# One-hots of a gather-and-sum kernel compare an operand in PSUM, and three groups are gathered before the main stage

**Trace summary.** One profiled execution on the slowest core, in us unless ns is written; L12 is line 12 of the kernel. 1 busy time (PEld: TensorE's weight loads), 2 busy tenths in 40 slices (PEclk: granted clock), 3 DMA queues, 4 the chain that ended last, 5 costly groups with the idle time before them and its releaser, 6 DMA issues. The chain is left out here.

```text
span 3204.9 us, 61858 instructions
## 1 busy us (share of the span) xinstructions
PE 2353.8 (73%) x15568; PEld 1901.2 (59%) x15569; DVE 1804.5 (56%) x3920; ACT 1465.7 (46%) x2676; POOL 2190.4 (68%) x2064
## 2 busy tenths in 40 slices
PE   4944666766767767777777777777748999898995
PEld 3723445555555556565665656656637777777774
DVE  6843444555555666677677777777769332322332
ACT  2512233333344444445555656666635554444442
POOL 0027777777777777777777777776706777777775
PEclk9967777778787887889789888988969999999998
DMA  5625555555555555556655666565532445454443
GB/s 171 197 79 151 151 157 156 162 170 149 175 169 164 176 165 170 171 178 174 183 172 177 184 176 185 169 180 173 159 98 5 76 78 81 77 80 80 78 79 46
DMA packets 231877, 450.52 MB, mean 141 GB/s; under 512 B 55819, under 2 KB 148783, under 8 KB 230770
## 3 DMA queue, kind: packets, MB, share of 16 engines
q0 software_dynamic: 114816, 265.53, 35.5%
q1 hardware_dynamic: 76616, 140.14, 13.5%
q10 hardware_dynamic: 39924, 38.86, 3.7%
HBM read 376.74 MB, written 69.01 MB: 139 GB/s over the span
## 5 line engine op out<-in xcount | busy, mean ns | idle before, releaser
L975 POOL DMA_INDIRECT m_rows<-table,src_col x1568 | 1600.9, 1021 | 541.9 <-issue 506.1
L1361 PE MATMUL m_A<-m_msg,m_by_edge 128*128 128x260 f32 x3920 | 1187.3, 467 | 264.7 <-issue 210.4
L1361 PEld LDWEIGHTS m_A<-m_msg,m_by_edge 128*128 128x128 f32 x3920 | 899.4, 236 | 462.6 <-issue 279.9
L1215 ACT ACTIVATE m_apart<-m_drow,nid 128x1024 bf16 x297 | 341.0, 1148 | 766.3 <-SPq L943 692.5
L1051 DVE TENSOR_TENSOR m_msg<-m_rows,m_A 128x2048 f32<-128x2048 f32 (+1 forms) x294 | 568.1, 1932 | 115.4 <-issue 108.9
L1347 PEld LDWEIGHTS m_E<-m_look_parts,m_by_node 128*128 128x128 bf16 x7104 | 233.0, 97 | 332.8 <-issue 296.4
L1347 PE MATMUL m_E<-m_look_parts,m_by_node 128*128 x7104 | 246.9, 167 | 245.9 <-ACT m_by_node L1218 245.1
L1569 POOL DMA_INDIRECT out<-x_con,x_to_i x206 | 329.2, 1598 | 111.3 <-issue 75.8
L1027 DVE TENSOR_TENSOR m_z<-m_E,m_rows 128x64 f32<-128x64 f32 x295 | 66.0, 224 | 572.0 <-PE m_E L1347 418.9
L1218 ACT ACTIVATE m_by_node<-m_apart,m_one 128x1024 bf16<-128x1024 bf16 x297 | 340.9, 1148 | 9.7
L1011 DVE SCALAR_TENSOR_TENSOR m_by_edge<-dst_col,m_less_base,row 128x1024 f32<-128x1024 f32 (+1 forms) x295 | 325.4, 1103 | 0.6 <-issue 0.4
(11 more groups left out here) (245 smaller groups left out, 2192.7 us busy)
## 6 DMA issues: line engine op xcount, KB each, us to landing
m_drow<-edges SPq DMA_DIRECT2D x196, 512.0 KB
m_rows<-table,src_col POOLq DMA_INDIRECT x1568
table<-f_rowbuf SPq DMA_DIRECT2D x14, 924.0 KB, 5.0
ydram<-m_y ACTq DMA_DIRECT2D x49, 264.0 KB
m_xb<-in_x ACTq DMA_DIRECT2D x48, 256.0 KB
out<-m_x ACTq DMA_DIRECT2D x48, 256.0 KB
f_xin<-in_x SPq DMA_DIRECT2D x13, 896.0 KB, 6.9
x_w<-in_L_ffn_expert_w SPq DMA_DIRECT2D x18, 256.0 KB, 5.5
```

The source lines that it names most:

```text
L975: nc.gpsimd.indirect_dma_start(rows[:, g % RING, j, :], None, table, bass.IndirectOffsetOnAxis(ap=K.src_col[:, g, j:j + 1], axis=0)).then_ ...
L1215: a.activation(apart[i][:, :], drow[:, bass.ds(g % RING, 1), :].rearrange("p a n -> p (a n)"), ACT.Abs, bias=K.nid[:, bass.ds(b, 1)], scal ...
L1361: m = t.matmul(psA[i][:, 0:MSG], by_edge[i][:, j, :], msg[i][:, j, :], start=(j == tiles[0]), stop=(j == tiles[-1]))
```

**Starting point.**

| what | before |
|---|---|
| median of 3 runs | 3205.76 us |
| profiled execution, and its span in the profile | 3206.61 us, 3204.9 us |
| granted TensorE clock, mean | 0.859 |
| busy: PE, DVE, ACT, POOL | 2353.8, 1804.5, 1465.7, 2190.4 us |
| indirect gathers L975, all 1568 | 1600.9 us busy, 1021 ns each, 541.9 us idle before them |
| one-hot by edge L1011, 1024 elements | 1280 ns |
| one-hot by edge L1011, 512 elements | 747 ns |
| messages L1051, 2048 elements | 2288 ns |
| product into PSUM L1044, 32 elements | 202 ns |
| addition of block sums L1071, 260 elements, one operand in PSUM | 418 ns |

**Reference program.**

```python
def gnn(feat, dist, W, w_att_src, w_att_dst, src, dst):     # feat = layernorm(x), n = 12500
    ft = (feat @ W).reshape(n, 4, 64)
    e_src = jnp.sum(ft * w_att_src, axis=-1, keepdims=True)
    e_dst = jnp.sum(ft * w_att_dst, axis=-1, keepdims=True)
    e = e_src[src] + e_dst[dst]
    e = jnp.where(e >= 0, e, 0.2 * e)
    ex = jnp.exp(e - segment_max(e, dst, n)[dst])
    a = ex / segment_sum(ex, dst, n)[dst] * dist
    return segment_sum(ft[src] * a, dst, n).reshape(n, 256)

def ffn(f, ...):                                            # 6 experts, 2 chosen for each node
    p = softmax(relu(f @ rw1 + rb1) @ rw2 + rb2)
    top_w, top_i = top_k(p, 2)
    h = relu(relu(f @ w1[e] + b1[e]) @ w2[e] + b2[e]) @ w3[e] + b3[e]
    return sum over the 2 chosen of h * softmax(top_w)

x = x + gnn(layernorm(x), edge_attr, ..., src, dst)
x = x + ffn(layernorm(x), ...)
```

**Modification.** Two things are changed. First, the one-hot by edge was one operation on VectorE with two full operands in SBUF (destinations minus the block's base, compared with a row of numbers). Now a small operation ahead of it writes destinations minus base for the group's 8 tiles (128x8) into free columns of a PSUM bank, and the one-hot is a comparison of that, in PSUM, with the row of numbers in SBUF. The small operation stands ahead of the wait for the block sums; the comparison waits for it. Second, the ring of gathered rows, the ring of spread destinations, the router's weights and their semaphores live from the tables' stage on. SyncE loads the first four groups' destinations and the router's weights at the start of the tables' stage; GpSimd gathers groups 0 and 1 in it, once the source columns are there, and group 2 in the stage of the lookup values. The main stage's gathers begin with group 3.

```diff
@@ -415,7 +416,15 @@
                 st.settle()
-def edge_tables(nc, edges, K, sched):
+def gather(nc, K, table, g):
+
+    for j in range(GT):
+        nc.gpsimd.indirect_dma_start(
+            K.rows[:, g % RING, j, :], None, table,
+            bass.IndirectOffsetOnAxis(ap=K.src_col[:, g, j:j + 1], axis=0)).then_inc(K.gathered[g % RING], 16)
+
+
+def edge_tables(nc, edges, K, sched, table, w):
@@ -452,6 +461,12 @@
         @block.sync
         def _(sp):
+            for i in range(RING):
+                sp.dma_start(K.drow[:, i, :], edges[1, i * GE:(i + 1) * GE].partition_broadcast(P)).then_inc(K.spread_row[i], 16)
+            rw1, rb1, rw2, rb2 = w[0:4]
+            sp.dma_start(K.r1[:, :, :], rw1.rearrange("(c p) n -> p c n", p=P)).then_inc(K.weights_in, 16)
+            sp.dma_start(K.r2[:, :], rw2).then_inc(K.weights_in, 16)
+            sp.dma_start(K.rb[:, :], rb1.rearrange("(p a) -> p a", a=1)).then_inc(K.weights_in, 16)
             sp.wait_ge(asked, 6)
             sp.dma_start(sched, tab_i[:, :]).then_inc(stored, 16)
             sp.wait_ge(stored, 16)
@@ -461,6 +476,9 @@
             nc.gpsimd.iota(blk_i[:, :], [[P, NBD]], base=0, channel_multiplier=0).then_inc(consts, 1)
             nc.gpsimd.iota(kk_i[:, :], [[1, 320]], base=0, channel_multiplier=0).then_inc(consts, 1)
             nc.gpsimd.iota(brow_i[:, :], [[1, 1]], base=0, channel_multiplier=1).then_inc(consts, 1)
+            pool.wait_ge(copied, 4)
+            for g in range(AHEAD - 1):
+                gather(nc, K, table, g)
         @block.tensor
         def _(pe):
@@ -608,6 +626,10 @@
         psb = ctx.enter_context(nc.psum_tensor("lt_psb", [P, 512], F32))
         steps, asked, turned = [ctx.enter_context(nc.semaphore("lt_" + n)) for n in ("steps", "asked", "turned")]
         block = ctx.enter_context(nc.Block("lookup_table"))
+
+        @block.gpsimd
+        def _(pool):
+            gather(nc, K, table, AHEAD - 1)
         @block.tensor
         def _(pe):
@@ -970,17 +985,11 @@
         @block.gpsimd
         def _(pool):
-            def gather(g):
-                for j in range(GT):
-                    nc.gpsimd.indirect_dma_start(
-                        rows[:, g % RING, j, :], None, table,
-                        bass.IndirectOffsetOnAxis(ap=K.src_col[:, g, j:j + 1], axis=0)).then_inc(gathered[g % RING], 16)
-
-            for g in range(NG):
+            for g in range(AHEAD, NG):
                 if g >= RING:
                     pool.wait_ge(gathered[g % RING], 16 * GT * (g // RING))
                     pool.wait_ge(slot_free, g - RING + 1)
-                gather(g)
+                gather(nc, K, table, g)
             for i in range(RING):
                 pool.wait_ge(gathered[i], 16 * GT * NCH)
@@ -1001,18 +1010,22 @@
                 group = dve.snap(groups[q], min_val=0, max_val=NG - 1)
                 return group, rows[:, bass.ds(group % RING, 1), :, :].rearrange("p a j n -> p (a j) n")
-            def edge_onehot(q):
+            def keep_block(q):
                 block = dve.snap(words[q][2], min_val=0, max_val=NB)
                 group = dve.snap(groups[q], min_val=0, max_val=NG - 1)
+                v.tensor_scalar(in_block[q], K.dst_col[:, bass.ds(group, 1), :].rearrange("p a j -> p (a j)"),
+                                less_base[:, bass.ds(block, 1)], None, ALU.add).then_inc(blocks_kept, 1)
+
+            def edge_onehot(k, q):
+
                 only = dve.snap(words[q][3], min_val=0, max_val=GT)
                 def compare(tiles, n):
-                    v.scalar_tensor_tensor(
-                        by_edge[q][:, tiles, :],
-                        K.dst_col[:, bass.ds(group, 1), tiles].rearrange("p a j -> p (a j)").unsqueeze(2).broadcast_to([P, n, P]),
-                        less_base[:, bass.ds(block, 1)], K.row[:, :].unsqueeze(1).broadcast_to([P, n, P]),
-                        ALU.add, ALU.is_equal).then_inc(edge_onehots, 1)
+                    dve.wait_ge(blocks_kept, k + 1)
+                    v.tensor_tensor(by_edge[q][:, tiles, :], in_block[q][:, tiles].unsqueeze(2).broadcast_to([P, n, P]),
+                                    K.row[:, :].unsqueeze(1).broadcast_to([P, n, P]), ALU.is_equal)\
+                     .then_inc(edge_onehots, 1)
                 with dve.If(only == GT):
                     compare(slice(0, GT), GT)
@@ -1059,9 +1072,10 @@
                 with dve.Else():
                     multiply(bass.ds(dve.snap(words[i][3], min_val=0, max_val=HALF), HALF), HALF)
                 before = dve.snap(words[i][0], min_val=0, max_val=NB)
+                keep_block(after)
                 fetch((i + 2) % 3, k + 2)
                 add_sums(k, before, after)
-                edge_onehot(after)
+                edge_onehot(k + 1, after)
             def add_sums(k, before, q):
@@ -1148,7 +1162,8 @@
             fetch(1, 1)
             add_score(0, 0)
             slope_score(0, 0)
-            edge_onehot(0)
+            keep_block(0)
+            edge_onehot(0, 0)
             index = lambda r: dve.snap(r, min_val=0, max_val=NPAIR - 1)
             dve.reg_mov(done, 0)
             with nc.Fori(0, NIT // TURNS, engines=(mybir.EngineType.DVE,), hint_back_edge=True) as lap:
@@ -1898,6 +1913,11 @@
         K.look = sb("look", [P, NBD, 2 * HEADS])
         K.src_col = sb("src_col", [P, NG, GT], I32)
         K.lg = sb("lg", [P, NB, NX])
+        K.rows, K.drow = sb("rows", [P, RING, GT, ROW]), sb("drow", [P, RING, GE])
+        K.r1, K.r2, K.rb = sb("r1", [P, 2, RH]), sb("r2", [P, NX]), sb("rb", [P, 1])
+        K.gathered = [ctx.enter_context(nc.semaphore(f"gathered{i}")) for i in range(RING)]
+        K.spread_row = [ctx.enter_context(nc.semaphore(f"spread_row{i}")) for i in range(RING)]
+        K.weights_in = ctx.enter_context(nc.semaphore("weights_in"))
         K.dst_col, K.dist_col = sb("dst_col", [P, NG, GT]), sb("dist_col", [P, NG, GT])
         with ExitStack() as early:
             sb = lambda n, s, d=F32: early.enter_context(nc.sbuf_tensor(n, s, d))
```

More of the change, by code:

```diff
@@ L31 @@
 RING = 4
+AHEAD = 3
 NCH = NG // RING
@@ L594, in _, with lookup_table @@
             v.nop().then_inc(asked, 1)
-def lookup_table(nc, K):
+def lookup_table(nc, K, table):
     with ExitStack() as ctx:
@@ L869, in main_stage @@
 def main_stage(nc, K, table, x, sched, ydram, w, out):
-    rw1, rb1, rw2, rb2 = w[0:4]
     with ExitStack() as ctx:
@@ L878, in sem @@
             return ctx.enter_context(nc.semaphore("m_" + n))
-        rows = sb("rows", [P, RING, GT, ROW])
-        drow = sb("drow", [P, RING, GE])
+        rows, drow = K.rows, K.drow
         by_edge = [sb(f"by_edge{i}", [P, GT, P]) for i in range(3)]
@@ L889, in main_stage @@
         sums = sb("sums", [P, AR, MSG])
-        r1, rb = sb("r1", [P, 2, RH]), sb("rb", [P, 1])
-        r2 = sb("r2", [P, NX])
+        r1, r2, rb = K.r1, K.r2, K.rb
         none = sb("none", [P, 2])
@@ L909, in main_stage @@
         wd = [a[:, 320:320 + GT * HEADS].rearrange("p (j h) -> p j h", h=HEADS) for a in psA]
-        gathered = [sem(f"gathered{i}") for i in range(RING)]
-        spread_row = [sem(f"spread_row{i}") for i in range(RING)]
+        in_block = [a[:, 360:360 + GT] for a in psA]
+        gathered, spread_row, weights_in = K.gathered, K.spread_row, K.weights_in
         gathers_seen = sem("gathers_seen")
@@ L917, in main_stage @@
         z_added = sem("z_added")
+        blocks_kept = sem("blocks_kept")
         z_kept, wd_made, slot_free = sem("z_kept"), sem("wd_made"), sem("slot_free")
@@ L921, in main_stage @@
         light_steps, apart_made, node_onehots = sem("light_steps"), sem("apart_made"), sem("node_onehots")
-        weights_in, ready = sem("weights_in"), sem("ready")
+        ready = sem("ready")
         x_in, y_made, y_turned, y_copied = sem("x_in"), sem("y_made"), sem("y_turned"), sem("y_copied")
@@ L943, in announce @@
                 sp.sem_inc(group_ready, 1)
[L945 to L949, removed]
             for i in range(RING - 1):
@@ L1910, in gnn_ffn_kernel @@
             sort_edges(nc, K, edges, sorted_edges)
-            edge_tables(nc, edges, K, sched)
-            lookup_table(nc, K)
+            edge_tables(nc, edges, K, sched, table, w)
+            lookup_table(nc, K, table)
         exact_bounds(nc, K, table, sched)
```

**Outcome.** New time over old: 0.9756, so faster.

The changed kernel takes 3122.82 us (median of 4 runs, 3119.2 to 3130.31) against 3204.53 us of the kernel before in the same comparison (4 runs, 3198.64 to 3207.13). The ratio is 0.9756, with a 95% interval of 0.973 to 0.9782. The forecast was 3126 us.

A forecast was written before the change was run, and what follows sets the result against it. The prediction took GpSimd's gathers to bound the kernel from about 240 to 2200 us. From 3206 us it subtracted 58 us for the one-hots and 22 us for early gathers: 3126 us, range 3095 to 3172 us.

The forecast's parts named there:

- The early gathers: Three groups gathered before the main stage: 30 us ahead, less 4 and about 4, for a gain of 22 us.
- That the gathers set the pace: From about 240 to 2200 us the kernel was said to run at the pace of GpSimd's gathers.
- The share of the one-hots: Main stage: three quarters of the gathers' excess of about 100 us, 75 us, was put on VectorE's one-hots.
- the work on finished pairs of blocks: VectorE's pair work in the main stage was given the rest of the gathers' excess of about 100 us.
- What of it is realized: 58 of the one-hots' 75 us were counted as gained, since the consumers take over toward the end.
- The added operation: The new small add on VectorE: about 0.2 us an item, some 60 us over 295 items, nearly all hidden.
- The rival: VectorE's chain of items sets the pace; 295 items pay 0.25 us each, 74 us: about 3258 us; slower given 0.04.
- the delay of the main stage: Eight gathers in the short stage behind the tables' stage were estimated to delay the main stage by 4 us.
- the sixteen gathers: Two groups' gathers were said to take 20 us and fit in the tables' stage.
- The wait on the first freed slot: At the main stage's early gathers, waiting on the first freed slot was put at about 4 us.
- the three groups gathered early: The main stage was to start three groups ahead, worth 30 us before deductions.
- The sum: Whole kernel: 3206 us less 58 us and less 22 us gives 3126 us.

**Why the prediction was right, and which of its steps missed.**

**The main cause.** The kernel became 81.7 us faster (3204.53 to 3122.82 us) mostly because a gather on GpSimd no longer waits for VectorE's one-hot. GpSimd's gathers follow each other with 0.30 us between them and set the pace of the main stage. A gather that started in the middle of VectorE's comparison of two SBUF operands was held until that ended (198 of the 272 that started in one took more than 1.0 us instead of 0.95); with the operand in PSUM none is held. The change of the one-hot alone took the kernel from 3195.36 to 3136.85 us, and the 1568 gathers of the changed kernel cost 95.7 us less (1021 to 960 ns each). With the early gathers and the same comparison, equally short (1219 ns), but its operand in SBUF, gathers were back at 1027 ns and the kernel at 3190.29 us. The early gathers are the smaller part: alone they gave 14.0 us (3195.36 to 3181.36 us).

The Trainium skill, "SBUF — State Buffer", section "Who interferes with whom", has a rule for this: a VectorE instruction with two SBUF inputs contends with a GpSimd instruction that reads SBUF, and a VectorE instruction with at most one SBUF input, outside the modes with two ports, doesn't contend. The traces agree on both sides: 198 gathers lengthened in one-hots before, none of some 230 after. The same section also infers that an operation on two tensors leaves the making of DMA descriptors alone; for these indirect gathers, which take their row numbers from SBUF, the traces show otherwise, and the measurement decides: a gather that started in a comparison of two tensors in SBUF took 1.69 us, and with all comparisons so the gathers took 1027 ns on average.

**That the gathers set the pace: right.** The growing lead shows it: 0.43 us a group (65.5 us over the 152 groups from 4 to 156).

**The share of the one-hots: too small.** The prediction put three quarters of the excess of about 100 us on them, 75 us. By what VectorE ran when each gather started, they were 98.3 of some 104 us; the work on finished pairs of blocks, to which the prediction left the rest, was some 6 us. The share was a guess, and could have been counted in the trace of the kernel before.

**What of it is realized: too large a share assumed, but the product right.** The prediction let 58 of 75 us through, losing 17. The one-hot change alone took 98.1 us off the gathers (1600.9 to 1502.8 us) and gave 58.5 us in the time; some 40 us were lost. Its waits for a free slot rose by as much, from 35.8 to 75.5 us, and 37.6 us of that rise lie behind 1700 us. There the destinations are sparse, so that a group has more items: an item of the changed kernel comes every 5.9 us (1700 to 2000 us), where it was every 9 us early in the stage (300 to 600 us), and TensorE and VectorE are three quarters busy. The two errors cancel; the 58 us were hit partly by luck.

**The added operation: right in kind.** It takes 0.22 us an item, 65.7 us in all, but VectorE's busy time rose by 19.5 us only, as the comparison became shorter and the addition overlaps its neighbours; the prediction left both out. Made twice, the gathers kept pace up to group 144 (within 2 us), and the last came 9.2 us later. So the first one costs at most about as much, by estimate, and nearly all of it at the end. The rival, that each of the 295 items pays and the kernel ends slower, is refuted: the second additions, 62 us by their own times, moved the time by about 10 us, not by 60 (the ratios to the kernel before are 0.9801 and 0.977, and their intervals overlap).

**The early gathers: 22 us forecast, 14 to 18 us found.** The step that failed is the delay of the main stage, put at 4 us. It was 9.3 us: 2.2 us because the sixteen gathers, said to fit into the tables' stage, ended behind VectorE's work there (208.41 against 207.59 us), the rest because eight gathers and the barrier outlast the short work on the lookup values. The wait on the first freed slot, put at 4 us, was 6.6 us. Against these two, the three groups gathered early were worth 33 us and not 30, because some of their gathers had been longer before, and the main stage's first gather started 1.7 us sooner behind the stage's start; this left 18.3 us at group 4. The early gathers alone gave 14.0 us of time and 17.1 us at the last gather. Without the third early group the kernel took 3114.11 us, against 3123.13 us of the changed kernel beside it, and its main stage started at 218.52 us instead of 226.05: that group held up everyone at a barrier for work that fitted free time behind it.

**The sum.** Forecast 58 + 22 = 80 us, measured 81.7 us. In the traces it is 18.3 us at group 4, plus 65.5 us up to group 156, less 7 us to the last gather, plus some 4 us behind it. The interval of the ratio puts the 81.7 us between 70 and 87 us, so that the forecast's distance of 2 us says little. A second comparison of the same two kernels gave 74.3 us (3197.39 to 3123.13 us), and the two changes made alone add up to 72.5 us (58.5 and 14.0), so nothing shows that they help each other.

**What to carry to other kernels.**

Where GpSimd issues gathers that set the pace, look in the timeline for gathers above their usual time and at what VectorE ran when they started. If it is an operation on two full SBUF operands, moving one into spare PSUM, even through an extra small operation, freed GpSimd here at little cost to VectorE. And work moved ahead of a barrier was free here only up to the end of the slowest other engine there: move what fits, and leave the rest where it was hidden.

**What the runs showed of the hardware that was not expected.**

- A held gather ends a fixed time after the VectorE operation. All 198 lengthened in one-hots before end 0.81 to 0.84 us behind the one-hot's end, and so do all 209 with the two-tensor comparison in SBUF: the one at 400.76 us ends at 402.45 us, and the comparison at 401.63 us. A gather alone takes 0.95 us, so by estimate it is held some 0.13 us after its start, and the loss is what is left of the operation then.
- Not every gather that starts in a one-hot is held. In the kernel before, all that kept their usual 0.95 us had started at most 0.09 us behind the one-hot's start, or with at most 0.14 us of it left.
- The small addition is no dearer into PSUM: 128x8 took 223 ns there and 251 ns into SBUF (means of some 280 each). The full comparison took 1217 ns with the PSUM operand and 1219 ns without.
- GpSimd's busy time alone doesn't tell waiting from work: a held gather shows as a longer gather, not as idle time.
